# Output projection, layer norm and router two blocks ahead of the shared tiles of a mixture of experts

### What is the reference?

```python
def _L0_attn_ref(hidden_states, Wq, bq, Wk, bk, Wv, bv, Wo, bo, rel_bias):   # x is (2, 2048, 256) f32, 16 heads of 16
    ...
    scores = jnp.einsum('bhqd,bhkd->bhqk', q * scale, k)
    ...
    scores = scores + position_bias * 8.0
    attn = jax.nn.softmax(scores.astype(jnp.float32), axis=-1).astype(scores.dtype)
    ctx_out = jnp.einsum('bhqk,bhkd->bhqd', attn, v)
    ctx_out = ctx_out.transpose(0, 2, 1, 3).reshape(B, S, N_EMBD)
    return ctx_out @ Wo + bo

def _L0_ffn_ref(x, w1s, w2s, w3s, W1, W2, W3, Wg):                            # 8 experts, inner size 1024
    def geglu(x, w1, w2, w3):
        return jax.nn.gelu(x @ w1, approximate=False) * (x @ w2) @ w3
    B, T, C = x.shape
    xf = x.reshape(-1, C)
    shared = geglu(xf, w1s, w2s, w3s)
    idx = jnp.argmax(xf @ Wg, axis=-1)
    final = jnp.zeros_like(xf)
    for e in range(N_EXPERTS):
        y = geglu(xf, W1[e], W2[e], W3[e])
        final = final + jnp.where((idx == e)[:, None], y, 0.0)
    return (shared + final).reshape(B, T, C)

x = _layernorm(x + _L0_attn_ref(x, ...), axis=-1)
x = _layernorm(x + _L0_ffn_ref(x, ...), axis=-1)
```

### Which lines change?

Stage A of blocks 0 and 1 now runs in the last head's turn, that of block n+2 beside the shared tiles of block n. The last eight shared tiles have none; `route` is cut into nine pieces that stand in the gaps of these tiles, two to a tile. The rows of `x1` are made and normalised in their final place; the copies by GpSimd (`stage`, `keep_x1`) go. The three splits of expert 0's weights stand behind the layer norm of blocks 2, 3 and 4. The loops over blocks are written out. The transpose of the first sorted tile stands behind the last shared up-projection, and the last shared down-projection behind the first routed up-projection.

```diff
-FIRST_A = {KC + 2: CTX_T[0], KC + 3: CTX_T[1], KC + 4: PROJECT[0], KC + 5: PROJECT[1], KC + 8: "normalise",
-           KC + 9: X1_T[0], KC + 10: X1_T[1], KC + 11: ROUTER}
+EARLY_A = 2
+FIRST_A = {KC + 1: [(0, CTX_T[0])], KC + 2: [(0, CTX_T[1])], KC + 3: [(0, PROJECT[0])], KC + 4: [(0, PROJECT[1])],
+           KC + 6: [(0, "normalise"), (0, X1_T[0])], KC + 7: [(0, X1_T[1])], KC + 8: [(0, ROUTER)],
+           KC + 9: [(1, CTX_T[0])], KC + 10: [(1, CTX_T[1])], KC + 11: [(1, PROJECT[0])], KC + 12: [(1, PROJECT[1])],
+           KC + 14: [(1, "normalise"), (1, X1_T[0])], KC + 15: [(1, X1_T[1]), (1, ROUTER)]}
...
-            stage(1)
-            keep_x1(0)
-            fetch(1, expert(0), 1)
-            split(1, 1, 0)
-            rstd_of(ln_a, 2, 0)
-            keep_x1(1)
-            with pool.Fori(2, NBLK) as a:
-                staged_before(a)
-                stage(a)
-                rstd_of(ln_a, a + 1, 0)
-                keep_x1(a)
-            split(1, 1, 1)
-            split(1, 1, 2)
+            for a in range(NBLK):
+                add_bias(a)
                 rstd_of(ln_a, a + 1, 0)
+                if a == EARLY_A - 1:
+                    pool.wait_ge(ctx_normed, BATCH * HEADS + 1)
+                    fetch(1, expert(0), 1)
+                if EARLY_A <= a < EARLY_A + 3:
+                    split(1, 1, a - EARLY_A)
...
+            for n in range(TILES):
+                a, j = divmod(n, JB)
+                ahead = a + EARLY_A
+
+                def beside(at):
+                    if ahead < NBLK:
+                        a_evac(ahead, A_PLACES.get((j, at)))
+                    elif at != 1:
+                        next(routes, None)
+
+                def middle():
+                    beside(0)
+                    if n + 1 < TILES:
+                        low_x1(n + 1)
+                    else:
+                        low_x(TILES)
+                    if n:
+                        take_shared(n - 1)
+                    beside(1)
+
+                tile(n, middle, lambda: beside(2))
...
+            for n in range(TILES):
+                a, j = divmod(n, JB)
+                ahead = a + EARLY_A
+
+                def beside(at):
+                    k = A_PLACES.get((j, at), "normalise")
+                    if ahead < NBLK and k != "normalise":
+                        a_step(ahead, k)
+                    elif (ahead, j, at) == (NBLK, 0, 1):
+                        count_rows()
+
+                up_proj(n, 0)
+                beside(0)
+                if n == TILES - 1:
+                    transpose_x(0)
+                if n:
+                    down_proj(n - 1, 0)
+                beside(1)
+                transpose_h(n)
+                beside(2)
             pe.wait_ge(route_ready, 1)
-            transpose_x(0)
             up_proj(TILES, slot_of(0))
             transpose_x(1)
+            down_proj(TILES - 1, 0)
             transpose_h(TILES)
```

More of the change, by code:

```diff
@@ L73 @@
 SLOTS = 3
+X1_GAP, X1_REST = 384, 72
 WCOLS = CB * INTER
@@ L241, in build_program @@
         probs = sb("probs", [P, RING * QB, BLK])
-        acc_sb = sb("acc_sb", [P, BLK])
-        recip = sb("recip", [P, JB, QB])
         gen_band = sb("gen_band", [P, TABLE])
@@ L262, in build_program @@
         s_x = ExitStack()
[L263 to L272, removed]
+        sa = pool_of(s_x)
+        x_res_late = sa("x_res_late", [P, JB, EMBD])
+        ctx_t_late = sa("ctx_t_late", [P, CB, BLK])
         best = sa("best", [P, TILES])
@@ L284, in build_program @@
         fslot = sa("fslot", [P, ROUTED_TILES])
-        s_route.close()
+        sa("before_x1", [P, X1_GAP])
+        x1 = sa("x1", [P, TILES, EMBD])
         s_x.close()
         slot_place.append(sb("slot_place2", [P, 2 * 3 * WCOLS]))
+        sb("x1_rest", [P, X1_REST])
+        s_y = ExitStack()
+        y_sb = pool_of(s_y)("y_sb", [P, EMBD])
+        s_y.close()
         logits = sb("logits", [P, TILES, EXPERTS])
@@ L294, in build_program @@
         expert_end = sb("expert_end", [P, EXPERTS + 2], INT32)
+        recip = sb("recip", [P, JB, QB])
         stats = sb("stats", [P, JB, 6])
@@ L300, in build_program @@
         sa = pool_of(s_tile)
-        x1_t = sa("x1_t", [P, CB, BLK])
+        x1_t = [sa(f"x1_t{i}", [P, CB, BLK]) for i in range(2)]
         x_stage = sa("x_stage", [P, EMBD])
         xt_hi, xt_lo = (sa(n, [P, CB, P], FP32R) for n in ("xt_hi", "xt_lo"))
+        s_early = ExitStack()
+        early = pool_of(s_early)
+        acc_sb = early("acc_sb", [P, BLK])
+        x_res_early = early("x_res_early", [P, JB, EMBD])
+        ctx_t_early = early("ctx_t_early", [P, CB, BLK])
+        s_early.close()
         hidden = sa("hidden", [P, 2, HALF])
         ht_hi, ht_lo = (sa(n, [P, IC, P], FP32R) for n in ("ht_hi", "ht_lo"))
-        y_sb = sa("y_sb", [P, EMBD])
         s_tile.close()
@@ L312, in build_program @@
         s_ffn.close()
+        x_res_of = lambda a: x_res_early if a < EARLY_A else x_res_late
+        ctx_t_of = lambda a: ctx_t_early if a < EARLY_A else ctx_t_late
+        x1_of = lambda t: (t + TILES // 2) % TILES
+        x1_rows = lambda a: x1[:, x1_of(a * JB):x1_of(a * JB) + JB, :]
         zero_filled = sem("zero_filled")
@@ L353, in build_program @@
         ctx_normed = sem("ctx_normed")
-        ctx_staged, x_res_loaded, x_res_ready = sem("ctx_staged"), sem("x_res_loaded"), sem("x_res_ready")
+        x_res_loaded, x_res_ready = sem("x_res_loaded"), sem("x_res_ready")
         a_in, a_out = sem("a_in"), sem("a_out")
-        x1_ready, x1_kept = sem("x1_ready"), sem("x1_kept")
+        x1_ready = sem("x1_ready")
         hot_ready, ranks_psum = sem("hot_ready"), sem("ranks_psum")
@@ L405, in steps @@
                     yield "scores", 2 * c + 5
-                if last and c in FIRST_A:
-                    yield "stage_a", FIRST_A[c]
+                if last:
+                    yield from (("stage_a", step) for step in FIRST_A.get(c, ()))
                 yield from late
@@ L573, in _ @@
                     load_stacks(h, b)
[L576 to L582, removed]
+            for a in range(NBLK):
+                if a:
+                    sp.wait_ge(a_out, a * A_STEPS - A_STEPS + PROJECT[1] + 1)
+                if a == EARLY_A:
+                    sp.wait_ge(av_done, HEADS * BATCH * KC + CREDIT_AV)
+                sp.dma_start(x_res_of(a)[:, :, :], x_blocks[a]).then_inc(x_res_loaded, 16)
             def load_stage(t, src):
@@ L712, in _ @@
                 split(0, 0, m)
[L715 to L718, removed]
             def add_bias(a):
                 pool.wait_ge(x_res_loaded, 16 * a + 16)
-                nc.gpsimd.tensor_tensor(x_res[:, :, :], x_res[:, :, :],
+                nc.gpsimd.tensor_tensor(x_res_of(a)[:, :, :], x_res_of(a)[:, :, :],
                                         bo_row[:, :].unsqueeze(1).to_broadcast([P, JB, EMBD]), ALU.add).then_inc(x_res_ready, 1)
[L725 to L731, removed]
-            pool.wait_ge(late_loaded, LATE_PARAMS * 16)
-            add_bias(0)
-            rstd_of(ln_a, 1, 0)
-            pool.wait_ge(ctx_normed, BATCH * HEADS + 1)
-            stage(1)
-            keep_x1(0)
-            fetch(1, expert(0), 1)
-            split(1, 1, 0)
-            rstd_of(ln_a, 2, 0)
-            keep_x1(1)
-            with pool.Fori(2, NBLK) as a:
-                staged_before(a)
-                stage(a)
-                rstd_of(ln_a, a + 1, 0)
-                keep_x1(a)
-            split(1, 1, 1)
-            split(1, 1, 2)
+            pool.wait_ge(late_loaded, LATE_PARAMS * 16)
+            for a in range(NBLK):
+                add_bias(a)
+                rstd_of(ln_a, a + 1, 0)
+                if a == EARLY_A - 1:
[3 more added lines that the diff above has]
+                    split(1, 1, a - EARLY_A)
             pool.wait_ge(zero_filled, 2 * 16)
@@ L755, in _ @@
                 pool.indirect_dma_start(out=sorted_x_d[:, :], out_offset=bass.IndirectOffsetOnAxis(ap=token_pos[:, t:t + 1], axis=0),
-                                        in_=x1[:, t, :], in_offset=None).then_inc(scattered, 16)
+                                        in_=x1[:, x1_of(t), :], in_offset=None).then_inc(scattered, 16)
             for e in range(1, EXPERTS):
@@ L864, in a_evac, with high_x1 @@
                     if k == X1_T[0]:
-                        act.wait_ge(f_xt_lo, a * JB + 1)
-                    dst = ctx_t[:, k - CTX_T[0], :] if k in CTX_T else x1_t[:, k - X1_T[0], :]
+                        act.wait_ge(f_xt_lo, (a - 1) * JB + 1)
+                    dst = ctx_t_of(a)[:, k - CTX_T[0], :] if k in CTX_T else x1_t[a % 2][:, k - X1_T[0], :]
                     nc.scalar.activation(dst, a_bank, ACT.Copy).then_inc(a_out, 1)
-            def high_x1(n, a, j):
+            def high_x1(n):
+                a, j = divmod(n, JB)
                 if j == 0:
@@ L873, in high_x1 @@
                 act.wait_ge(f1_done, 2 * n + 1)
```

(146 more changed lines are left out.)

### Where does the old version spend its time?

One profiled execution on the slowest core, in us unless ns is written; L12 is line 12 of the kernel. 1 busy time (PEld: TensorE's weight loads), 2 busy tenths in 40 slices (PEclk: granted clock), 3 DMA queues, 4 the chain that ended last, 5 costly groups with the idle time before them and its releaser, 6 DMA issues.

```text
span 1945.4 us, 34359 instructions
## 1 busy us (share of the span) xinstructions
PE 1768.2 (91%) x11023; PEld 984.7 (51%) x11024; DVE 678.1 (35%) x1544; ACT 1175.6 (60%) x1444; POOL 423.8 (22%) x248
## 2 busy tenths in 40 slices
PE   6949999999999999999999999999986998999950
PEld 5822222222222222222222388888875887888850
DVE  6642222222222222222222344434462233333336
ACT  2229999999999999999999833332321222222210
POOL 5225000000000000000000041111157856455026
PEclk9969999999999999999999999999988999999985
DMA  5999424334243342433424020000004223122014
GB/s 137 324 229 243 65 32 64 54 42 64 32 64 57 39 64 33 63 57 39 64 36 71 12 76 11 11 11 11 11 18 142 87 99 132 38 86 92 27 43 146
DMA packets 141923, 142.39 MB, mean 73 GB/s; under 512 B 78752, under 2 KB 117024, under 8 KB 137888
## 3 DMA queue, kind: packets, MB, share of 16 engines
q1 hardware_dynamic: 123392, 102.20, 26.0%
q0 software_dynamic: 10416, 36.71, 5.5%
q10 hardware_dynamic: 8080, 3.03, 0.8%
HBM read 99.50 MB, written 42.40 MB: 73 GB/s over the span
## 4 chain that ended last, share of the span: by engine, by line
PE 81%; POOL 4%; DVE 4%; ACT 3%; DMA 3%; issue 3%; SPq 2%; ACTq 1%; DVEq 0%; POOLq 0%
PE psum L1435 25%; PE psum L1419 20%; PE psum L1522 18%; PE psum L1533 9%; PE psum L1542 3%; ACT probs L858 3%; DMA x_stage<-sorted_x_d 2%; POOL y_rows L781 2%; POOL sorted_x_d L755 2%; PE psum L1482 1%; PE psum L1448 1%; ACTq L841 1%; PE psum L1341 1%; DMA x_blk<-in_L_attn_hidden_states 1%; PE psum L1477 1%
## 5 line engine op out<-in xcount | busy, mean ns | idle before, releaser
L858 ACT ACTIVATE probs<-psum 128x1024 f32<-128x1024 f32 x1024 | 946.3, 1104 | 52.6 <-DVE psum L1077 45.9
L1435 PE MATMUL psum<-probs,v_stack 128*32 128x512 f32 x4096 | 547.3, 606 | 0.5 <-ACT probs L858 0.5
L1419 PE MATMUL psum<-q_stack,k_stack 64*128 64x512 f32 x2048 | 458.5, 492 | 22.1 <-ACT probs L858 14.7
L1419 PEld LDWEIGHTS psum<-q_stack,k_stack 64*128 64x128 f32 x2048 | 186.8, 184 | 550.6 <-ACT probs L858 519.0
L1077 DVE TENSOR_TENSOR psum<-psum,band 128x256 f32<-128x256 f32 (+3 forms) x608 | 217.2, 359 | 654.1 <-PE psum L1419 643.4
L1522 PE MATMUL psum<-w_parts,xt_hi 128*128 (+1 forms) x1088 | 353.6, 407 | 8.0 <-issue 4.8
L883 ACT ACTIVATE hidden<-psum 128x512 f32<-128x512 f32 x136 | 81.3, 598 | 324.7 <-PE psum L1522 324.7
L1522 PEld LDWEIGHTS psum<-w_parts,xt_hi 128*128 128x128 f32 x1088 | 203.9, 191 | 60.9 <-issue 16.3
L1522 PE MATMUL psum<-w_parts,xt_lo 128*128 (+1 forms) x544 | 217.4, 400 | 0.0
L722 POOL TENSOR_TENSOR x_res<-x_res,bo_row 128x1024 f32<-128x1024 f32 x8 | 19.2, 2394 | 891.5 <-DMA x_res<-in_L_attn_hidden_states 891.5
L1533 PE MATMUL psum<-w_parts,ht_hi 128*128 (+1 forms) x1088 | 204.8, 289 | 6.5 <-DVE ht_lo L1170 3.3
(11 more groups left out here) (179 smaller groups left out, 1054.3 us busy)
## 6 DMA issues: line engine op xcount, KB each, us to landing
w_raw<-in_L_ffn_W POOLq DMA_DIRECT2D x24, 1024.0 KB, 7.7
k_stack<-k_d SPq DMA_DIRECT2D x64, 256.0 KB
q_stack<-q_d SPq DMA_DIRECT2D x64, 128.0 KB
k_stack<-k_d SPq DMA_DIRECT2D x64, 128.0 KB
k_stack<-far_d SPq DMA_DIRECT2D x64, 112.0 KB
sorted_x_d<-zeros SPq DMA_DIRECT2D x1, 5120.0 KB, 17.5
x_stage<-sorted_x_d SPq DMA_DIRECT2D x37, 128.0 KB, 2.0
sorted_y_d<-y_sb SPq DMA_DIRECT2D x36, 128.0 KB, 1.7
```

The source lines that it names most:

```text
L858: nc.scalar.activation(probs[:, at:at + 2, :], score_buf[BUF[n]], ACT.Exp).then_inc(exp_done, 1)
L1419: last = mm(buf[:, slot, :], k_stack[par][group, kc * P:(kc + 1) * P], q_stack[par][group, at:at + BLK], start=True, stop=True)
L1435: last = mm(p_acc[VCOLS * qb:VCOLS * (qb + 1), :], v_stack[b][:, kc, :], probs[:, c % RING * QB + 2 * half + slot, :], start=kc == 0, stop ...
```

### What were the times without the change?

| what | us or share |
|---|---|
| median of 3 runs (lowest, highest) | 1950.62 (1947.56, 1950.9) |
| the profiled execution, and its span | 1947.19, 1945.4 |
| TensorE matmuls busy | 1768.2, 91% |
| TensorE weight loads busy | 984.7, 51% |
| ScalarE busy | 1175.6, 60% |
| VectorE busy | 678.1, 35% |
| GpSimd busy | 423.8, 22% |
| mean granted clock of TensorE | 0.962 |

### What did the forecast say?

TensorE was taken to bound the shared tiles, then the scatter alone the path from the positions. Positions 19 us earlier, less 3 for queued work and clock and 2 for splits and attention waits, gave 14 off: 1936.6 us, range 1926 to 1947.

### What happened to the run time?

Slower: a run takes 0.71% more time than it did.

| kernel | median, us | lowest to highest | ratio to the kernel before, 95% interval |
|---|---|---|---|
| before (5 runs) | 1949.28 | 1944.76 to 1950.9 | |
| after (5 runs) | 1962.12 | 1961.31 to 1964.62 | 1.0071 [1.0057, 1.0085] |

The prediction had 1936.6 us, in a range of 1926 to 1947. The profiled execution has a span of 1960.3 us, where before it was 1945.4.

What follows compares the result with a forecast made beforehand.

Steps and rivals of the forecast that it cites:

- the gain from the early routing: Last eight shared tiles: routing cut into pieces, two to a tile, gives its positions at 1429.5 us, 19 us earlier.
- the sole path from the positions to the first sorted tile: Between routing and routed tiles: only the scatter runs from 1448.75 to 1491.40 us, and it keeps its 42.65 us.
- the positions 36.5 us behind the start of the last eight shared tiles: Last eight shared tiles: starting near 1393 us, positions come mid-fourth tile, at 1393 + 3 x 9.30 + 5.59 + about 3 = 1429.5.
- 10 us of idle time left at TensorE, half of the gap: First sorted tile: TensorE reaches its transpose near 1463.7 us, scatter ends near 1472; some 10 us idle, about half the gap.
- 19 - 3 = 16: From the last eight shared tiles on: 19 us from earlier positions, less 3 for queued work and the clock.
- 3 us off for queued work and a slower clock: Behind the first sorted tile's wait: one down-projection and one transpose queued, clock not back at once; 3 us off the gain.
- the term of 2 us for the splits and for the waits in attention: Normalisation and attention: 2 us off the gain for three splits now beside normalisation and for in-order waits in attention.
- the way to slower: Splits: six operations each hold up a VectorE operation about 4 us, 24 against 19 gained, near 1956 us; slower 0.05.
- next to no loss from stage A in the last head: Last head, TensorE nearly full: one moved stage A block, 7.31 us, brings no gain; shared tile starts near 1393, not 1385.64.
- the forecast sum: Whole kernel: 19 us from earlier positions, less 3 and 2, gives 14 us faster, so 1936.6 us; faster 0.87.

### Why was the prediction wrong?

**The cause.** The change was 12.8 us slower because three weight splits on GpSimd (8.1 us each), with the addition of the next block's residual and bias queued behind each (2.34 us), run while VectorE does the normalise operations of the same block, and hold those up: four operations took 8.16 instead of 1.38 us, TensorE stood 6.6 us at the transposes behind them, and ran slower for a while after each gap. With the splits, and so the additions behind them, put behind the normalise operations of the same blocks, the kernel took 1937.2 us against 1962.1, which is also 12 us faster than the kernel before; the three blocks concerned took 131.9 instead of 157.9 us. With only the splits moved in the kernel before, that one went from 1949.2 to 1961.3 us.

**Right in size, not in place: the gain from the early routing.** The prediction took the scatter to be the sole path from the positions to the first sorted tile, with 42.65 us, the positions 36.5 us behind the start of the last eight shared tiles, and 10 us of idle time left at TensorE, half of the gap. Measured: 42.7, 38.6 and 10.3 us. From the start of those tiles to the end, the kernel before took 1945.4 - 1385.64 = 559.8 us and the one after 1960.3 - 1427.62 = 532.7. The first holds 7.31 us of stage A that the second does earlier, so 27.1 - 7.3 = 19.8 us were gained, where the sum had 19 - 3 = 16. That the positions set the time was shown by beginning the routing three tiles later, in the kernel with the splits put behind: 27.2 us slower, with 38.5 us of waiting at the first sorted tile.

But the wait at the first sorted tile did not become shorter: 10.37 us before, 10.34 after, as TensorE reaches it earlier too. Half of the idle time did go, elsewhere. From the start of the last eight shared tiles until some 35 us behind that wait, TensorE stood 22.8 us before and 11.8 after; the largest piece that went is the 6.7 us for the one-hot rows, which two VectorE operations beside a split had held up. Part of the rest lies in quicker matmuls behind the wait: the first routed up-projection took 5.59 us where it had taken 7.91. There the prediction had taken 3 us off for queued work and a slower clock, and two shared down-projections stand behind the wait now, not the one that it counted. So the sum came out near in part by luck.

**Wrong: the term of 2 us for the splits and for the waits in attention.** It measured 34 us. 26.0 lie in the three blocks with a split. The other 8.2 lie in the last head: from the transposes of the context to the first shared up-projection it went from 1120.36 - 1081.91 = 38.45 to 1136.83 - 1082.90 = 53.93 us, of which 7.31 are the moved block's own work. 34.2 - 19.8 = 14.4 us, where the spans of the two profiled executions differ by 14.9 (the medians by 12.8).

**Why the term was so wrong.** Its evidence was in hand: a one-hot operation of 4.16 us beside a split operation of 4.56 us, against 0.43 us without one. The prediction used it for the operations that lose a split, and named the same price for those that gain one only as the way to slower: six split operations at 4 us each, 24 us, ending near 1956 us. That was the case. Its size, 24 us against 26.0 in the three blocks, is right in part by luck: where only the splits were moved, three blocks lost 6.67 us each, 20.0 in all, and the rest goes with the bias addition, which it didn't count (the normalise operations took 6.12 us without it and 8.16 with it). For its 2 us the prediction gives no reason. But the order of the code makes the two meet every time: on GpSimd the split follows the reciprocal root without a wait and lasts 8.1 us, and VectorE, which needs that root, comes to the normalise operations 2.9 us later. And there is no slack behind them: with the splits put behind, they end at 1167.06 us, and TensorE reaches the transposes at 1167.26.

The Trainium skill has a mechanism for this, on the page "SBUF — State Buffer", section "Who interferes with whom": VectorE and GpSimd share a pair of ports, a VectorE operation in a mode that uses two SBUF ports contends with GpSimd, as does one with two SBUF inputs where the GpSimd operation reads SBUF, and the later one is blocked for the whole instruction of the other. This trace agrees in the hold-up: one normalise operation took 4662 ns at most, beside split operations of up to 4.50 us, where 409 ns is the median; operations with one operand in PSUM kept their 0.69 us beside a split. Whether the normalise operation, which reads one tensor and two values per row, uses both ports is not shown by any run: alone it took 0.41 us, about as long as an operation of the same shape with two SBUF inputs (0.42).

**Also wrong, of less weight: next to no loss from stage A in the last head.** The prediction expected no gain there, and had the waits within its 2 us. TensorE stood from 1095.95 to 1103.52 us while the layer norm of block 0 went through VectorE and GpSimd. Some 2 us of that are the same hold-up: the four normalise operations took 3.50 us there, beside a bias addition of 2.34, and 1.38 in the kernel before. A kernel with more steps of the head between that block's projection and its transposes (and the splits behind the normalise operations) took 1934.3 us, against 1937.2 without the spacing, with overlapping intervals: the scores of those steps need VectorE themselves, and queue behind the layer norm there. How the 8 us divide between this, block 1's layer norm with nothing beside it, and the slower clock behind both stays open. The kernel with the splits put behind took 1937.2 us, next to the forecast 1936.6, but not by the forecast sum: against the kernel before it gained some 20 us from the last eight shared tiles on (532.5 us to the end, and 7.3 us of stage A moved ahead), and lost some 9 ahead of the shared tiles.

### What carries over to other kernels?

When work on GpSimd is moved, look at which event starts it and which VectorE operations need the same event; the two meet in every iteration, not by chance, if the work lasts longer than VectorE takes to come (here 8.1 us against 2.9). A short wait that lets the VectorE operation go first costs GpSimd little where it has time to spare, and here was worth 25 us. And where an earlier piece of a profile shows an operation at ten times its usual length, carry that price over to every place where the change makes the same two engines meet.

### What did the runs show of the hardware?

- The hold-up goes by instruction and adds up over a queue of GpSimd instructions: with two split operations in a row the four normalise operations took 6.12 us, with the bias addition of 2.34 us directly behind the split 8.16 us. One by one, the four took 0.85, 4.65, 2.50 and 0.40 us in the changed kernel: each of the first three ended about 0.15 us after a GpSimd operation, so one got through at each gap of under 0.1 us between GpSimd operations.
- A gap of TensorE costs more than its length: with a wait of 6.6 us, a block of four shared tiles took 53.57 us in the changed kernel, 9.3 more than one without a split. Behind the wait that ended at 1174 us eight transposes took 1.71 us and four took 1.12, against 0.87 and 0.51 in a block without a gap; by windows of the kernel after the granted clock was 0.77 in the 10 us with the gap and 0.61 in the 3 us behind it, so most of that stretch was at the lower of the two levels (1.2 of 2.4 GHz):

```profile
1165.00:1175.00 10.00, 3.36 (x25) 3.15 (x25) 9.44 (x7) 0.58 (x2) 8.45 (x3) 0.77 0.01 2
1175.00:1178.00 3.00, 3.00 (x17) 2.91 (x16) 1.07 (x2) 2.12 (x4) 0.00 (x0) 0.61 0.00 0
```
